# Self- and cross-attention of a decoder group run as one pipeline of 32 chunks instead of two of 16

**Profile.** How to read it: one execution, slowest core, us unless ns; L and a number is a source line. 1 busy time by engine, 2 the same in 40 slices (tenths; PEclk the granted TensorE clock), 3 DMA queues, 4 the chain that set the end, 5 groups by cost and what they waited for, 6 DMA issues and landing times. The chain is left out here.

```text
span 1805.7 us, 38296 instructions
## 1 busy us (share of the span) xinstructions
PE 1551.4 (86%) x15424; PEld 1203.0 (67%) x15424; DVE 1367.0 (76%) x3127; ACT 684.8 (38%) x1381; POOL 645.1 (36%) x914
## 2 busy tenths in 40 slices
PE   6789979999889989899799998899898997998363
PEld 4567668666676667766586676766677666866252
DVE  4542889769896798868897698967988678975595
ACT  3443434435334343434344353343434343442100
POOL 8400743227430455207432174304552074320050
PEclk9889989999789998899898998899888998989656
DMA  6000022000310003100220003100031002200040
GB/s 208 1 1 21 1 73 78 1 27 0 95 57 12 16 13 101 38 12 16 67 83 3 27 1 94 57 12 16 11 103 38 12 16 61 81 10 17 22 129 6
DMA packets 28325, 73.87 MB, mean 41 GB/s; under 512 B 3288, under 2 KB 14584, under 8 KB 27768
## 3 DMA queue, kind: packets, MB, share of 16 engines
q1 hardware_dynamic: 28152, 71.42, 13.5%
HBM read 64.73 MB, written 2.75 MB: 37 GB/s over the span
## 5 line engine op out<-in xcount | busy, mean ns | idle before, releaser
L500 PE MATMUL ps<-pt,VM 96*128 96x128 f32 (+1 forms) x2048 | 277.0, 280 | 3.9 <-issue 3.8
L500 PEld LDWEIGHTS ps<-pt,VM 96*128 96x128 f32 (+1 forms) x2048 | 255.1, 196 | 7.9 <-issue 6.8
L883 POOL TENSOR_TENSOR KM<-kT,early 128x512 f32<-128x512 f32 (+1 forms) x256 | 229.9, 908 | 58.4 <-PE ps L500 51.5
L500 PEld LDWEIGHTS ps<-tab,hit 80*128 80x128 bf16 x7680 | 212.6, 99 | 55.9 <-DVE hit L1311 20.1
L500 PEld LDWEIGHTS ps<-w_proj,hT 128*128 128x128 f32 x2048 | 235.8, 192 | 16.8 <-issue 13.4
L500 PE MATMUL ps<-tab,hit 80*128 80x32 bf16 x7680 | 215.8, 181 | 30.4 <-DVE hit L1311 16.7
L500 PE MATMUL ps<-KM,qT 128*128 128x308 f32 (+1 forms) x512 | 236.7, 557 | 5.6 <-POOL KM L883 2.1
L791 ACT ACTIVATE hT<-ps 128x512 f32<-128x512 f32 x256 | 152.9, 597 | 227.8 <-PE ps L500 227.7
L500 PE MATMUL ps<-w_proj,hT 128*128 128x128 f32 x2048 | 237.8, 275 | 0.0
L500 PE MATMUL ps<-xT,w_fc 128*128 128x512 f32 x512 | 237.6, 607 | 0.0
L936 POOL TENSOR_TENSOR scratch<-scratch 128x160 f32<-128x160 f32 x256 | 151.6, 612 | 228.3 <-DVE scratch L1218 226.1
(11 more groups left out here) (161 smaller groups left out, 2200.9 us busy)
## 6 DMA issues: line engine op xcount, KB each, us to landing
hit<-u_rows SPq DMA_DIRECT2D x128, 400.0 KB, 3.7
tab<-tab SPq DMA_DIRECT2D x8, 480.0 KB, 3.8
xin<-in_x_dram SPq DMA_DIRECT2D x8, 256.0 KB, 3.3
w_fc<-in_L_ffn_fc_w_dram SPq DMA_DIRECT2D x1, 2048.0 KB, 18.5
out_dram<-xs SPq DMA_DIRECT2D x16, 128.0 KB, 1.9
late<-in_late_dram SPq DMA_DIRECT2D x1, 1453.0 KB, 11.7
ctxin<-in_ctx_dram SPq DMA_DIRECT2D x8, 154.0 KB
hT<-in_mask_BxS_if_dram SPq DMA_DIRECT2D x1, 1232.0 KB, 13.0
```

The costliest lines, as they stand in the source:

```text
L500: return pe.matmul(o, lhsT, rhs, start=start, stop=stop)
L883: pool.tensor_tensor(KM[:, i % 4, :, 0:nk], spread_rows(kT[:, b * nk:(b + 1) * nk], HC), headmask[:, c * HC:(c + 1) * HC].unsqueeze(2).bro ...
```

**Old kernel.**

| | kernel before |
|---|---|
| time, median of 3 runs | 1806.67 us |
| the profiled execution's own time | 1807.33 us |
| its span in the profile | 1805.7 us |
| mean granted TensorE clock | 0.902 |
| TensorE matmuls busy | 1551.4 us (86%) |
| VectorE busy | 1367.0 us (76%) |
| ScalarE busy | 684.8 us (38%) |
| GpSimd busy | 645.1 us (36%) |

**Computes.**

```python
x = _layernorm(x + _L0_attn_ref(x, ...))                 # causal softmax attention with ALiBi bias
x = _layernorm(x + _L0_xattn_ref(x, ctx_1024, ctx_1024, ...))   # softmax cross-attention, 77 keys
x = _layernorm(x + _L0_ffn_ref(x, gate_w, fc_w, proj_w))        # 8 experts, the best 2 by gate
x = _layernorm(x + _L1_attn_ref(x, ...))                 # linear attention (elu + 1)
x = _layernorm(x + _L1_xattn_ref(ctx_1024, ctx_1024, x, mask, ...))  # 5 sampled keys per head
x = _layernorm(x + _L1_ffn_ref(x, W_fc, W_proj))         # squared relu, 5 spiking steps
```

```python
att = jnp.einsum('bqhd,bkhd->bhqk', q, k) * scale / temperature + bias
y = jnp.einsum('bhqk,bkhd->bqhd', jax.nn.softmax(att, axis=-1), v)
```

**Patch.** The two pipelines become one of 38 steps over 32 chunks. As a sequence of self-attention ends, its residual, layer norm, transposition (x1T) and query product (q2T) are done for that sequence alone, in steps 11 to 27, while chunks of the following sequences are under way. Keys and values of cross-attention (k2T, v2) are made in steps 8 and 10 into buffers of their own. VectorE reads the output product straight from PSUM; the ScalarE copy of it (yo) is gone. The first two transposes ahead of the gates move to the third-last step. The next group's input is loaded in step 20 rather than at its start, and the steps of half y have new places in BEHIND.

```diff
-    steps = ["load", "xT0", "prep1"] + [("a1", i) for i in range(NATT)]
-    steps += ["kv2", "xT1", "prep2"] + [("a2", i) for i in range(NATT)]
+    steps = ["load", "xT0", "prep1"] + [("a", i) for i in range(NATT)]      # NATT = 32 + 6
     steps += ["xT2", "gates"] + [("m", i) for i in range(2 * NE + 2)] + ["end"]
...
 # BEHIND, order of half y on two engines
 "pe":
-        ... "xT1": [("head", 0)], "prep2": [("head", 1), ("head", 2)], ("a2", 1): [("head", 3)],
-        ("a2", 2): [("head", 4)], ("a2", 4): [("head", 5)], ("a2", 8): [("head", 6)], ...
+        ... ("a", 21): ["uT", ("head", 0)], ("a", 23): [("head", 1)], ("a", 24): [("head", 2), ("head", 3),
+        ("head", 4), ("head", 5), ("head", 6)], ("a", 27): [("head", 7)], ("a", 29): [("head", 8)], ...
 "dve":
-        "prep2": [("head", 0), ("head", 1), ("head", 2)], ("a2", 1): [("head", 3)], ("a2", 3): [("head", 4)],
-        ("a2", 6): [("head", 5)], ("a2", 7): [("score", 0)], ...
+        ("a", 22): [("head", 0)], ("a", 24): [("head", 1), ("head", 2), ("head", 3), ("head", 4), ("head", 5),
+        ("score", 0)], ("a", 26): [("head", 6)], ...
...
 # sync engine
-                if step == "load":
+                if (step == "load" and g is START) or (step == ("a", 20) and g[1] + 1 < G):
...
 # TensorE, attention(g, i)
+                if i == 8:
+                    project(g, "k2T", w2_k[:, :], cT[:, :, 1:1 + NKEY])
+                if i == 10:
+                    project_rows(g, "v2", w2_v[:, :], lambda b: cT[:, b, 1:1 + NKP], D, NKP)
+                b = later(i, 14)                       # steps 14, 18, 22, 26
+                if b is not None:
+                    pe.wait_ge(ln_ready.sem, ln_ready.at(g, b + 1))
+                    pe.transpose(ap(("x1T", b))[:, 0:P], xs[:, b, :], ident[:, :]).then_inc(wr(name), 1)
+                b = later(i, 15)
+                if b is not None:
+                    project(g, ("q2T", b), w2_q[:, :], xT[:, b * P:(b + 1) * P])
...
+                if i == LAST - 2:
+                    transpose_third(g, 0)
+                    transpose_third(g, 1)
...
-                elif step == "kv2":
-                    project(g, "k2T", w2_k[:, :], cT[:, :, 1:1 + NKEY])
-                    project_rows(g, "v2", w2_v[:, :], lambda b: cT[:, b, 1:1 + NKP], D, NKP)
-                elif step == "xT1":
-                    pe.wait_ge(ln_ready.sem, ln_ready.at(g, 1))
-                    transpose_x(g, 1, xs)
-                elif step == "prep2":
-                    project(g, "q2T", w2_q[:, :], xT[:, :])
-                    pe.wait_ge(em("q2T"), product_read(g, "q2T"))
...
 # VectorE, attention(g, i)
+                j = output_of(i - 2)
+                if j is not None and j < NOUT - 1:
+                    normalize(g, ys, xs, ln_ready, rs_ready, j + 1, [j % B])
+                j = output_of(i - 1)
+                if j is not None:
+                    moments(g, ys, var_ready, [j % B])
                 if i == LAST:
-                    moments(g, ys, var_ready, s)
-                    normalize(g, ys, xs, ln_ready, rs_ready, s)
+                    output(g, NOUT - 1)
+                    moments(g, ys, var_ready, [B - 1])
+                    normalize(g, ys, xs, ln_ready, rs_ready, NOUT, [B - 1])
...
+            def output(g, j):
+                dve.wait_ge(wr(name), product_done(g, name))
+                dve.tensor_tensor(ys[:, b, :], ap(name)[:, 0:D], xb[:, b, :], ALU.add).then_inc(em(name), 1)
```

More of the change, by code:

```diff
@@ L35 @@
 START = (0, 0)
-CHAIN = (49, 75)
+CHAIN = (55, 75)
 PACKS = {
@@ L82, with later, keys_of @@
 NCHUNK = B * NCH
-NATT = NCHUNK + 6
+NALL = 2 * NCHUNK
+NATT = NALL + 6
 LAST = NATT - 1
+NOUT = 2 * B
 def output_of(i):
-    return B - 1 if i == LAST else (i - 11) // NCH if i >= 11 and (i - 11) % NCH == 0 and i < LAST - 1 else None
+    return NOUT - 1 if i == LAST else (i - 11) // NCH if i >= 11 and (i - 11) % NCH == 0 and i < LAST - 1 else None
 def divided_in(i):
-    return B - 1 if i == LAST - 1 else (i - 9) // NCH if i >= 9 and (i - 9) % NCH == 0 and i < LAST else None
+    return NOUT - 1 if i == LAST - 1 else (i - 9) // NCH if i >= 9 and (i - 9) % NCH == 0 and i < LAST else None
+def later(i, n):
+    return (i - n) // NCH if i >= n and (i - n) % NCH == 0 and i < n + NCHUNK else None
+def keys_of(k):
+    return (P, NKEY)[k // NCHUNK]
 def plan_products(banks):
@@ L101, in plan_products @@
         banks.product(name, bank)
[L102 to L114, removed]
+    for i in range(NATT):
+        if i < NALL:
+            banks.product(("S", i), i % 2)
+        if i in (8, 10):
+            banks.product("k2T" if i == 8 else "v2", 2)
+        if later(i, 14) is not None:
+            banks.product(("x1T", later(i, 14)), 2)
+        if later(i, 15) is not None:
+            banks.product(("q2T", later(i, 15)), 2)
+        if 4 <= i < NALL + 4:
+            banks.product(("PT", i - 4), 2)
+        if output_of(i) is not None:
+            banks.product(("y", output_of(i)), 2)
+    for j in range(NOUT):
+        banks.product(("PV", j), 3)
     banks.product(("xT", 2), 0)
@@ L162 @@
     "sp": {
[L163 to L166, removed]
+        ("a", 15): ["xT3"], ("a", 30): ["uT", ("head", 0)], ("a", 34): [("head", 1)], "xT2": [("head", 2),
+           ("head", 3), ("head", 4)], ("m", 0): [("head", 5), ("head", 6)], ("m", 2): [("head", 7), ("head", 8),
+           ("head", 9), ("head", 10), ("head", 11)], ("m", 3): [("head", 12), ("head", 13)], ("m", 4): [("head", 14),
+           ("head", 15)], ("m", 16): [("tab", 1)], "end": ["out"],
@@ L167 @@
     },
     "pe": {
[L169 to L175, removed]
+        "prep1": ["xT3"], ("a", 1): ["kv4"], ("a", 2): ["kvsum"], ("a", 4): ["nd"], ("a", 9): ["y4"], ("a", 11): [
+           "xT4"], ("a", 12): ["q5", "off"], ("a", 21): ["uT", ("head", 0)], ("a", 23): [("head", 1)], ("a", 24): [
+           ("head", 2), ("head", 3), ("head", 4), ("head", 5), ("head", 6)], ("a", 27): [("head", 7)], ("a", 29): [
+           ("head", 8)], ("a", 30): [("head", 9)], ("a", 31): [("head", 10)], ("a", 36): [("head", 11),
+           ("head", 12)], ("a", 37): [("head", 13)], "xT2": [("head", 14)], "gates": [("head", 15)], "gate_shares": [
+           ("tab", 0)], ("m", 0): [("head", 16)], ("m", 5): ["c5T"], ("m", 6): ["y5"], ("m", 9): ["xT5", ("tab", 1),
+           "h6"], ("m", 10): ["y6"],
@@ L181 @@
+        ("m", 8): ["xT5", "h6"],
     },
     "pool": {
[L183 to L187, removed]
+        ("a", 8): ["xT3"], ("a", 10): ["norm4b"], ("a", 12): ["xT4"], ("a", 24): [("head", 1), ("head", 2),
+           ("head", 3), ("head", 4), ("head", 5)], ("a", 27): [("head", 6)], ("a", 29): [("head", 7)], ("a", 31): [
+           ("head", 8)], ("a", 32): [("head", 9)], ("a", 33): [("head", 10)], ("a", 34): [("head", 11)], ("m", 0): [
+           ("head", 12), ("head", 13), ("head", 14), ("head", 15), ("head", 16), "norm5b"], ("m", 15): ["out"],
@@ L195 @@
[L195 to L200, removed]
+        "xT0": ["xT3"], ("a", 2): ["elu"], ("a", 3): ["kvmask"], ("a", 5): [("ratio", 0)], ("a", 7): [("ratio", 1)],
@@ L522, in cols, with attention @@
                 return lambda b: t[:, b * P:(b + 1) * P]
[L524 to L527, removed]
-                if b is not None:
[L529 to L539, removed]
+            def attention(g, i):
+                if i < NALL:
+                    b = i // NCH % B
+                    if i == 0:
+                        pe.wait_ge(em("q1T"), product_read(g, "q1T"))
+                    elif i >= NCHUNK and i % NCH == 0:
+                        pe.wait_ge(em(("q2T", b)), product_read(g, ("q2T", b)))
+                    pe.wait_ge(km_ready.sem, km_ready.at(g, i + 1))
+                    pe.wait_ge(em(("S", i)), bank_free(g, ("S", i)))
+                    nk = keys_of(i)
+                    mm(ap(("S", i))[:, 0:HC * nk], qT[:, b * P:(b + 1) * P], KM[:, i % 4, :, 0:nk])\
+                        .then_inc(wr(("S", i)), 1)
+                if i == 8:
+                    if g is START:
+                        pe.wait_ge(late_loaded, 16 * NLOAD[2])
+                    project(g, "k2T", w2_k[:, :], cT[:, :, 1:1 + NKEY])
+                if i == 10:
+                    project_rows(g, "v2", w2_v[:, :], lambda b: cT[:, b, 1:1 + NKP], D, NKP)
+                b = later(i, 14)
+                if b is not None:
+                    name = ("x1T", b)
+                    pe.wait_ge(ln_ready.sem, ln_ready.at(g, b + 1))
+                    pe.wait_ge(em(name), bank_free(g, name))
+                    pe.transpose(ap(name)[:, 0:P], xs[:, b, :], ident[:, :]).then_inc(wr(name), 1)
+                b = later(i, 15)
+                if b is not None:
+                    pe.wait_ge(em(("x1T", b)), product_read(g, ("x1T", b)))
+                    project(g, ("q2T", b), w2_q[:, :], xT[:, b * P:(b + 1) * P])
+                if 4 <= i < NALL + 4:
@@ L546, in attention @@
[L546 to L549, removed]
```

(114 more changed lines are left out.)

200 lines of the change are left out of this document (90 added, 110 removed).

**After the run.** The edit cost 1.5% of the run time.

The changed kernel took 1832.14 us (median of 4 runs, 1829.17 to 1840.67) against 1807.55 us before (4 runs, 1803.93 to 1809.51): a ratio of 1.0146 with a 95% interval of 1.0108 to 1.0184. It is slower by 1 to 2%. The profiled execution took 1840.67 us, its span is 1839.0 us.

The account below looks back on a forecast made before the run. VectorE, beside TensorE, was taken to bound the pipelines, and neither engine the joint. Savings of 56 us for seven groups and 9 us for the lone one made 65 us, some 5 held back: 1747 us, between 1712 and 1786 us.

Parts of the forecast that it names:

- At the joint neither engine is full: Between self- and cross-attention, over 20 us TensorE works 14.05 us and VectorE 14.63 us, at granted clock 0.66; chunks can cover it.
- The 9 us: Estimated saving in the group that runs alone, where TensorE works 12.8 us from 60 to 80 us.
- six VectorE links, six ScalarE copies and six pairs on GpSimd: Small operations added to each group by the change, for which 1.5 us a group was taken off the gain.
- 5.4 us of VectorE's idle time at the first joint and 2 at the second: Fillable VectorE idle time in a group: about 5.4 us at the first joint, 2 of 3.6 us at the second.
- the clock gives 2: TensorE regains some granted clock; only 2 us a group were added because VectorE bounds the neighbouring stretch.
- the 8 us a group: Net saving claimed per group from filled VectorE idle time and clock, less the added links; 56 us for seven groups.
- The other half's block of five sampled heads: Inside the pipeline, VectorE serves it before attention's chunks and TensorE runs dry: 10 us a group, about 1825 us; slower: 0.08.
- What a group saves counts seven times: Eight groups follow one another, so a group's saving counts about seven times, and once more in the first, which runs alone.

**Why the prediction was wrong.**

The prediction was 1747 us, faster by 60; measured were 1832 us, slower by 25. Of these 85 us, 24 are waits of TensorE at one PSUM bank, shown by an experiment. The other 61 are the gain that did not arrive: with these waits taken out, the kernel took 1808 us and not 1747.

Some words for what follows: a group is four sequences; half x of it is the attention and the experts, half y the later layers, which run beside half x of the next group. A chunk is four heads of one sequence. The joint is the stretch between self- and cross-attention where all four sequences waited for one layer norm.

**The main cause of the loss.** The change puts ten products of a group (transposition and query product for each of four sequences, keys and values of cross-attention), which lay in other banks before, into PSUM bank 2, which also takes the transposed probabilities of every chunk, each just ahead of these transposes. The eight output products lay there before too, but VectorE, the fuller of the two reading engines (1369.5 us busy against 681.7), now reads all of them, where ScalarE read six before. TensorE takes its products in the order of the program, and the program makes it wait each time until ScalarE or VectorE has read the bank: 20.9 + 14.3 + 13.3 + 13.0 = 61.5 us in the run, where the kernel before had 28.4 us of such waits.

With the same products moved in the order of TensorE and ScalarE to where other products cover their reading, and ScalarE again copying the output product, the changed kernel took 1808.2 us, a ratio to the kernel before of 1.0009 (0.9995 to 1.0024); as changed it was 1.0146. The order alone brought 15 us (1817.1 us). The copy alone brought nothing (1843.7 us), with VectorE now waiting 51.6 us for ScalarE; on top of the new order it is worth 7 to 9 us.

Three things stay open. The edit moves the copies in ScalarE's order together with the products in TensorE's, and the two were not tried apart. No run gave the products another bank and left the order. And the sum of the waits is no measure of the time: with the five sampled heads of half y spread over four steps they were 80.5 us, and the kernel took 1826.3 us.

The Trainium skill says in "Perfetto Trace Analysis", section "Matmuls", that independent matmul groups "should rotate through different PSUM banks so the ACT/DVE evacuation of one overlaps the next group's matmuls". This case's traces agree in part: with products of other banks in between, the waits of the probabilities' transposes are 2.8 us, and 14.3 us stay, now ahead of the query product, which needs the copied transposition itself. "PSUM — Partial Sum Buffer", also of the Trainium skill, section "PSUM bank collisions raise a hardware error", asks for semaphores by bank and quadrant, or more simply by bank, and not by address. This kernel's are by bank, and no run here took one away.

**Step by step.**

- *"At the joint neither engine is full, and the next sequence's chunks can cover it."* Right in what it saw. In the group that runs alone the joint went: the granted clock from 60 to 80 us rose from 0.83 and 0.66 to 1.00, and the group lost 4.7 us. I had taken 9 us. Without the bank waits it loses 9.7 us. The 9 us were an estimate and not added up from terms, so that they come so close is in part luck.
- *"The change adds about six VectorE links, six ScalarE copies and six pairs on GpSimd, for which I take 1.5 us a group."* This step failed, and it turned the sign. The count of the work was about right: VectorE's busy time hardly moved (1367.0 to 1369.5 us). But the prediction put the place of the small products in their bank, and what stands behind them in TensorE's queue, at nothing. The run without these waits shows their size: 24 us by the medians. Between the profiles, which lie 34 us apart, it is 4.2 us in a shared group (216.3 to 212.1) and 5 us in the first (169.9 to 164.9).
- *"5.4 us of VectorE's idle time at the first joint and 2 at the second can be filled, and the clock gives 2."* This step failed too, and it is the larger part of the miss. With the bank waits gone a shared group takes 212.1 us against 211.2 before, so nothing of the 8 us a group arrived. What the runs showed in its place is that the waits moved. In one shared group TensorE's waits for the layer norm fell from 9.0 to 4.1 us, and waits for VectorE to read the scores came in, 5.5 us; one of them, 2.7 us, stands behind seven operations of half y on VectorE. Over the whole run these waits are 36.9 us against 1.6 before. At the joint VectorE is then busy 27.82 of 30 us instead of 24.64, but in the 40 us behind it 35.62 instead of 37.41, and the low clock moved there: the granted clock of the two stretches is 1.00 and 0.87 instead of 0.76 and 0.97.
- Why the fill did not arrive stays open. VectorE's waits for the loads of half y's sample rows, which had run beside the joint, went from 13.8 to 35.0 us in the run. But with VectorE's first sampled head two steps later they were 14.6 us, and the kernel took 1838.9 us; they came back as waits for the output product. I take it that VectorE together with its fixed order sets the length. It is busy 126 of the 143 us of the stretch, but it was busy 124 of 143 before as well, so it is the order rather than the load that would have to do it. No run made VectorE's load smaller or put half y back into its old places, so this is argued and not shown.
- *"The other half's block of five sampled heads could cost 10 us a group and bring 1825 us."* The time came out near this, for another reason. Spreading the block gave 1826.3 us, at most 6 us in the whole run and not clear of noise. With the bank waits gone it gave 6.6 us (1808.2 to 1801.7 us), clear of noise; that kernel is 0.4% faster than the one before (ratio 0.9958, 0.9942 to 0.9974).
- *"What a group saves counts seven times, and once more in the first."* Right as bookkeeping: -4.7 us once, +5.1 us six times and +7.1 us behind the eighth input are the 33 us between the spans.

**What to carry to other kernels.**

When a long product is cut into several small ones, cost not only their busy time but the place of each in TensorE's queue and in its PSUM bank: who reads it, how soon that engine gets to it, and which product of the same bank comes next. Let a product of another bank follow one that has to be read out; here such an order took 15 us off. And do not count idle time of an engine as free until its waits are followed one step further: here a wait taken away came back at the next product that the same engine had to read.

**What the runs showed that I had not expected.**

- ScalarE, busy 37% of the span, is not always the better reader. Copying the output product there instead of on VectorE brought nothing with the old order (1832.1 and 1843.7 us, slower if anything) and gained 7 to 9 us with the new one (1817.1 to 1808.2 us).
- Moving half y's sample places and heads up together cost 103 us (1935.2 us), though the places alone cost 1 us and spreading the heads without moving them up cost nothing. TensorE was busy 1616.9 us instead of 1573.2 for the same number of matmuls there, at a mean granted clock of 0.871 instead of 0.905.
